# Counting edges below 49 bounds: seven comparisons and reductions over seven bounds each in place of 49 counts over one

## The edit

The 49 operations, each of which compared the 416 columns of `src_t` with one bound and summed the result as it went, become 14: seven comparisons of `src_t` with seven bounds at once (`compare`, 7 x 416 = 2912 elements in a partition) and seven reductions of the result (`count`). They share one buffer `lower` of [128, 7, 416]; a comparison waits until the reduction before has read it. The comparisons stand in turns 50 to 56 and the reductions in turns 51 to 57, where the single counts stood in turns 12 to 60. Within a turn they come behind `mark`, `add` and `bias` and ahead of the parts of the node update.

```diff
-            FIRST_BOUND = 12
+            PART = 7
...
-            bounds, lower = tmp("bounds", [P, NB]), tmp("lower", [P, 2, T])
+            bounds, lower = tmp("bounds", [P, NB]), tmp("lower", [P, PART, T])
...
-            below_made = sem("below_made")
+            lowered, below_made = sem("lowered"), sem("below_made")
...
+                def compare(n):
+                    hold(dve, below_made, n)
+                    dve.tensor_tensor(lower[:, :, :], src_t[:, :].unsqueeze(1).to_broadcast([P, PART, T]),
+                                      bounds[:, n * PART:(n + 1) * PART].unsqueeze(2).to_broadcast([P, PART, T]), ALU.is_lt).then_inc(lowered, 1)
+
                 def count(n):
-                    hold(dve, below_made, n - 1)
-                    dve.tensor_scalar(lower[:, n % 2, :], src_t[:, :], float(BUCKET * n), 0.0, ALU.is_lt, ALU.add,
-                                      accum_out=below[:, n:n + 1]).then_inc(below_made, 1)
+                    dve.wait_ge(lowered, n + 1)
+                    dve.tensor_reduce(below[:, n * PART:(n + 1) * PART], lower[:, :, :], AX.X, ALU.add).then_inc(below_made, 1)
...
-                    if t in range(FIRST_BOUND, FIRST_BOUND + NB):
-                        count(t - FIRST_BOUND)
+                    if t in range(51, 51 + NB // PART):
+                        count(t - 51)
+                    if t in range(50, 50 + NB // PART):
+                        compare(t - 50)
```

## The program it belongs to

```python
# layer 1: a message per edge, summed per target node
m_input = jnp.concatenate([x[src], x[dst], edge_attr_64], axis=-1)
h = relu(m_input @ W1 + b1)
messages = relu(h @ W2 + b2)
agg = segment_sum(messages, dst, num_segments=N)
updated = x + relu(agg @ Wn + bn)
x = layernorm(x + layer_norm(updated, gamma, beta))
...
# layer 3: weighted rows, summed per source node (rows = src, cols = dst)
side = segment_sum(edge_weight[:, None] * x[dst], src, num_segments=N)
x = layernorm(x + (x + 3 * side) / 4)
```

## Baseline

| | before |
|---|---|
| median of 3 runs | 2994.92 us (2993.89 to 3004.34) |
| profiled execution: time, span | 2994.92 us, 2993.1 us |
| busy in the span | PE 71%, PEld 58%, DVE 56%, ACT 26%, POOL 59% |
| mean granted TensorE clock | 0.66 |
| message stage: first gather issued, last addition of sums | 947.4 us, 1490.7 us |
| 49 counts (L1525) | first at 1025.7 us, last at 1268.3 us |

### Profiler output for the unedited kernel

How to read it: one execution, slowest core, us unless ns; L and a number is a source line. 1 busy time by engine, 2 the same in 40 slices (tenths; PEclk the granted TensorE clock), 3 DMA queues, 4 the chain that set the end, 5 groups by cost and what they waited for, 6 DMA issues and landing times. The chain is left out here.

```text
span 2993.1 us, 38713 instructions
## 1 busy us (share of the span) xinstructions
PE 2121.4 (71%) x10463; PEld 1743.4 (58%) x10463; DVE 1661.9 (56%) x4127; ACT 785.2 (26%) x2380; POOL 1751.3 (59%) x1742
## 2 busy tenths in 40 slices
PE   5448888888675889999834777777654756666377
PEld 2337777777664778778723666666643433434277
DVE  4257777777412343442434666666767855555366
ACT  2356666665122334334300000000000000000044
POOL 3477777770002777777537777776053777777700
PEclk9655555555556999999965555555566666666689
DMA  5755555550102333333224444444002222222165
GB/s 203 256 147 148 149 149 146 142 141 19 36 18 65 95 85 99 82 100 99 72 82 130 136 134 135 135 135 127 11 16 61 84 84 83 82 84 81 60 217 174
DMA packets 246429, 321.84 MB, mean 108 GB/s; under 512 B 107278, under 2 KB 162339, under 8 KB 244869
## 3 DMA queue, kind: packets, MB, share of 16 engines
q0 software_dynamic: 66560, 163.90, 19.4%
q1 hardware_dynamic: 179621, 155.13, 17.5%
HBM read 257.89 MB, written 62.55 MB: 107 GB/s over the span
## 5 line engine op out<-in xcount | busy, mean ns | idle before, releaser
L1251 POOL DMA_INDIRECT e_gathered<-msg_src_table,src_idx x416 | 402.0, 966 | 276.2 <-POOLq L365 149.7
L622 POOL DMA_INDIRECT e_gathered<-rel_src_table,rel_idx x416 | 431.2, 1037 | 180.3 <-issue 123.1
L2359 POOL DMA_INDIRECT rows_by_src<-e_weighted,e_row x416 | 418.5, 1006 | 162.2 <-issue 107.3
L1676 POOL DMA_INDIRECT e_kv<-kv_table,e_idx x416 | 420.9, 1012 | 125.9 <-issue 124.8
L1723 PE MATMUL e_ps_q<-e_window,e_spread 64*128 64x128 f32 x832 | 215.1, 438 | 112.9 <-DMA e_window<-q_table 69.4
L665 PE MATMUL e_ps_r<-e_window,e_spread 64*128 64x128 f32 x832 | 215.3, 438 | 76.7 <-DMA e_window<-rel_dst_table 37.7
L679 PE MATMUL e_ps_a<-e_typed,e_rel 128*128 128x72 f32 x832 | 206.1, 430 | 80.1 <-DVE e_typed L807 80.1
L1723 PEld LDWEIGHTS e_ps_q<-e_window,e_spread 64*128 64x128 f32 x832 | 185.2, 325 | 128.9 <-DMA e_window<-q_table 94.2
L679 PEld LDWEIGHTS e_ps_a<-e_typed,e_rel 128*128 128x128 f32 x832 | 185.1, 328 | 105.3 <-DVE e_typed L807 88.8
L665 PEld LDWEIGHTS e_ps_r<-e_window,e_spread 64*128 64x128 f32 x832 | 185.1, 325 | 101.1 <-issue 60.0
L1512 DVE TENSOR_TENSOR e_shifted<-e_ps_m,e_b 128x512 f32<-128x512 f32 x104 | 71.8, 690 | 293.1 <-PE e_ps_m L1347 283.8
(11 more groups left out here) (437 smaller groups left out, 4525.2 us busy)
## 6 DMA issues: line engine op xcount, KB each, us to landing
n_rows<-rows_by_src SPq DMA_DIRECT2D x26, 1032.0 KB
e_offsets<-group_offsets SPq DMA_DIRECT2D x208, 128.0 KB
e_keys<-tile_keys SPq DMA_DIRECT2D x104, 128.0 KB
e_window<-rel_dst_table SPq DMA_DIRECT2D x416, 32.0 KB
e_mixed<-in_edge_attr_dram SPq DMA_DIRECT2D x103, 128.0 KB
rel_src_table<-t_up SPq DMA_DIRECT2D x5, 2560.0 KB
e_gathered<-rel_src_table,rel_idx POOLq DMA_INDIRECT x416
e_gathered<-msg_src_table,src_idx POOLq DMA_INDIRECT x416
```

The source lines that it names most:

```text
L622: pool.indirect_dma_start(gathered[:, q % GS, j, :], None, rel_table, bass.IndirectOffsetOnAxis(ap=rel_idx[:, q * J + j:q * J + j + 1], ax ...
L1251: pool.indirect_dma_start(gathered[:, q % GS, j, :], None, msg_table, bass.IndirectOffsetOnAxis(ap=src_idx[:, q * J + j:q * J + j + 1], ax ...
L1676: pool.indirect_dma_start(kv[:, slot, j, :], None, kv_table, bass.IndirectOffsetOnAxis(ap=idx[:, half, k * J + j:k * J + j + 1], axis=0)). ...
L2359: pool.indirect_dma_start(in_order, bass.IndirectOffsetOnAxis(ap=row[:, q // 2 % RS, q % 2 * J + j:q % 2 * J + j + 1], axis=0), weighted[: ...
```

## Expected

It took VectorE's long turns, which make TensorE wait in the message stage, to set the time: 2994.9 + 18.4 - 4 = 3009.3 us, plus about 1 us for clock, so 3010 us, 8 in 10 between 3001 and 3018.

## Timing with the edit

The edit cost 0.70% of the run time.

| | before | after |
|---|---|---|
| median, both measured side by side | 2996.88 us (6 runs) | 3019.24 us (3014.41 to 3021.68, 6 runs) |
| ratio, 95% interval | | 1.0070 (1.0053 to 1.0087): slower by 0.7% |
| message stage: first gather issued to last addition of sums | 947.4 to 1490.7, 543.3 us | 949.3 to 1512.8, 563.5 us |
| 416 gather instructions on GpSimd, busy | 402.0 us | 421.0 us |

The ratio stands for about 21 us, and the message stage grew by 20.2 us.

What follows compares the result with a forecast made beforehand.

Steps and rivals of the forecast that it cites:

- Duration of the new operations: Message stage, VectorE: each comparison or reduction over 2912 elements costs about 3.1 us, read from operations over 5096 elements.
- Delay by VectorE's turns: Message stage, turns 51 to 56: TensorE waits for VectorE's last addition in turns with pairs, 18.4 us in all.
- VectorE's idle time, 4.53 us before most bias additions: Message stage: VectorE has time left, idling 4.53 us for TensorE's result before most bias additions.
- About 1 us for a lower clock: TensorE after the new waits: a lower granted clock adds about 1 us.
- Gathers as an unchanged supply: Message stage: GpSimd's gathers take about as long as TensorE's work per 512 edges; no term for slower gathers.
- 4 us given back at waits for gathers: Message stage after the pairs: TensorE runs groups back to back, its gaps waiting for gathers returning about 4 us.
- The other side, 2998 us: Message stage: six gather buffers and later gather waits absorb most delay; ends at 2998 us, no difference; same 0.46.

Runs made afterwards that it cites:

- VectorE's load alone: Changed kernel with 14 unused 3.18 us reductions as its pairs in turns 50 to 57, single counts in turns 1 to 49; ratio 1.0068 against the kernel before.

## Looking back

### Why the prediction missed a second cause, and where it held

The prediction said 3010 us, slower, from one cause: VectorE's turns become longer than TensorE's. The ratio 1.0070 (1.0053 to 1.0087) on the 2994.92 us of before is 3015.9 us, within its range of 3001 to 3018; the measured median of 3019.24 us lies 1.2 us above it, beside a kernel before that measured 2996.88 us. That one cause came so near is partly luck: the second cause, enough for 16.6 us by itself, ran beside the first and added little.

**The main cause.** The message stage is 20.2 us longer because two things happen at once, and each alone nearly makes the whole. VectorE's 6.4 us more a turn, beside normalisations, keep TensorE waiting: with reductions in place of the comparisons, so that no gather was held, the kernel was slower by a factor of 1.0068 and the stage by 18.7 us (that kernel also has the single counts in earlier turns, which alone gave 1.0008 and 4.2 us). And each comparison, with two inputs in SBUF, holds one gather instruction of GpSimd until it is over: with the same comparisons in early turns, where VectorE has time, the factor was 1.0064 and the stage 16.6 us longer, and with reductions in their places 1.0001 and 0.5 us. Together they gave 1.0070 and 20.2 us. The delays run beside each other and are not added: TensorE, late anyway, finds most of the late gathers ready when it comes. Behind the turns with the pairs, its products with gathered rows waited 3.0 us for them before and 0.5 us after the change.

**Duration of the new operations: right.** 3.1 us each were read from operations of 5096 elements; they measured 3.18 us.

**Delay by VectorE's turns: right in size.** Forecast 18.4 us by the end of the turns with pairs. With VectorE's load alone, TensorE's product with `w2` for the group of turn 60 came 17.7 us later than before, counted from the first gather. The single steps were less exact: 5.9 and 7.6 us came with the two normalisations, forecast as 5.6 and 6, and then 0.4 us where 2.7 were forecast. After the change it was 19.7 us later; the rows are TensorE's timeline before and after:

```profile
1266.56 1.06 PE L1347 MATMUL e_ps_m<-e_w,e_hidden 128*128 128x128 f32 x8
```

```profile
1288.22 1.06 PE L1347 MATMUL e_ps_m<-e_w,e_hidden 128*128 128x128 f32 x8
```

That is 21.66 us, less 1.9 us by which the stage began later.

**VectorE's idle time, 4.53 us before most bias additions: misread.** It is about that before 15 of the 104, in turns with a projection on TensorE. In plain turns it is 2.38 us, as in this row of the kernel before. The forecast delays lie in turns with a normalisation or a projection, so the sum does not hang on it.

```profile
1400.65 0.69 DVE L1512 TENSOR_TENSOR e_shifted<-e_ps_m,e_b 128x512 f32<-128x512 f32 x1 [2.38 <-PE e_ps_m L1347]
```

**About 1 us for a lower clock: very likely too small.** From 1220 to 1268 us TensorE's granted clock was 0.96 before and 0.75 after, and work that takes 1.08 us at the higher clock took 1.94 at the lower. With just one reduction of 3.18 us a turn in turns 50 to 56, its waits beside the normalisations grew by 4.5 us in all, but it fell 9.7 us behind; there the clock from 1220 to 1250 us was 0.77, against 0.94 before. How much of it would have gone into waits anyhow was not tried. The 18.4 us have no term for it and agree with a measured 17.7 that holds it, so this agreement too is partly luck.

**Gathers as an unchanged supply: wrong.** The prediction took GpSimd's gather instructions as going on at their pace, whatever VectorE runs. Seven of them took 2.80 to 3.69 us in place of 0.94, and all together 421.0 us in place of 402.0. The trace of before already shows it on a small scale. An operation with two SBUF inputs (`z` times `gamma`) held a gather for 1.57 us, while an operation with no input that writes 128x3712 elements held none. So writing much isn't what holds a gather:

```profile
1215.77 0.83 DVE L1559 TENSOR_TENSOR e_r<-e_z,e_gamma 128x640 f32<-128x640 f32 x1
1215.84 1.57 POOL L1251 DMA_INDIRECT e_gathered<-msg_src_table,src_idx  x1 [0.30 <-issue]
```

```profile
948.04 3.15 DVE L1580 MEMSET agg<- 128x3712 f32 x1 [12.12 <-issue]
948.62 0.94 POOL L1251 DMA_INDIRECT e_gathered<-msg_src_table,src_idx  x1 [0.30 <-issue]
```

The Trainium skill bears on it (SBUF — State Buffer, Who interferes with whom): an instruction of VectorE with two inputs in SBUF contends with one of GpSimd that reads SBUF, and on this chip a reduction never contends. The same page (SBUF: two separate sides) says that whoever comes second is blocked until the first is over. The trace agrees where the gather comes second, 2.96 us beside the comparison and 0.94 beside the reduction. In the other order it shows no block: the comparison that began at 1218.20 us, 0.21 us into a gather, took 3.19 us, no longer than the rest. The section on who interferes with whom also reports that `tensor_tensor` did not stall a DMA issued from GpSimd, and infers why; for the indirect gathers of this kernel the measurement says otherwise. They read their row numbers from SBUF (`src_idx`); that this is what makes the difference was not tried.

**4 us given back at waits for gathers: wrong.** From the product for the group of turn 60 to the one for the last group TensorE took 220.3 us before (1266.6 to 1486.9) and 220.8 after (1288.2 to 1509.0): on balance nothing came back. The held gathers are not the reason, for with no gather held it was 221.2 us (1284.0 to 1505.2), so the term fails by itself. The gaps at the products were 3.0 us before, not 4, and 0.5 us after. With VectorE's load alone, 2.2 us did come back where TensorE had waited for gathers before the change (about 1410 us), but the two normalisations around that place took 2.7 us. TensorE waited longer there for VectorE: 3.32 and 3.37 us in place of 2.51 and 2.44 us. Behind the longer wait its products ran at the lower clock. The timelines at the last normalisation within the edges show it, first before, then with VectorE's load alone:

```profile
1437.10 1.08 PE L1356 MATMUL e_ps_a<-e_mixed,e_message 128*128 128x64 f32 x8 [2.44 <-DVE agg L1521]
1438.01 1.10 PE L1335 MATMUL e_ps_h<-e_rhs,e_lhs 128*128 128x512 f32 x2
1438.95 1.05 PE L1340 MATMUL e_ps_h<-ident,e_gathered 128*128 128x128 f32 x8
```

```profile
1453.87 1.11 PE L1357 MATMUL e_ps_a<-e_mixed,e_message 128*128 128x64 f32 x8 [3.37 <-DVE agg L1522]
1454.78 2.02 PE L1336 MATMUL e_ps_h<-e_rhs,e_lhs 128*128 128x512 f32 x2
1456.59 1.82 PE L1341 MATMUL e_ps_h<-ident,e_gathered 128*128 128x128 f32 x8
```

From the start of the first to the start of the third it took 1.85 us before and 2.72 here. By these rows, time that was counted as slack had kept the next wait short and the clock up.

**The other side, 2998 us, did not come.** It needed six gather buffers to absorb the delay. GpSimd did go on without a pause after the change (with VectorE's load alone it waited 5 us for free buffers). But TensorE then had its own work to catch up with, at 3.98 us a group and 6.2 us in projection turns.

### What to carry to other kernels

Work moved onto an engine with idle time has to fit the gap of each turn, not the stage's average: here the gaps were mostly 2.4 to 4.5 us, and pairs of 6.4 us beside normalisations made the stage 18.7 us longer, while the same reductions one a turn in early turns cost nothing. Before a long two-input VectorE operation is put beside indirect gathers, look at the gather instructions in the timeline: if GpSimd issues them back to back and sets the pace, the time they are held is lost to the stage: 14.5 us of longer gather instructions came with a stage 16.1 us longer. Two causes of the same size can hide behind each other; taking one away then shows hardly any gain, and only runs with each alone tell them apart.

### What the runs showed of the hardware

A gather instruction that met a comparison of 128x2912 elements with two SBUF inputs took up to 3.77 us in place of 0.94, and beside a one-input reduction of the same 2912 elements it kept 0.94 us. In the kernel before, the other VectorE operations sort the same way. Take the gathers issued at least 0.1 us after the start of such an operation and 0.25 us before its end. The 8 of them beside one with two SBUF inputs took 1.10 us or more. The 28 beside one with at most one SBUF input took 0.95 us at most: a comparison with one bound, the bias addition (its other input is in PSUM), a reset of 3712 columns. The first moment is an exception. A gather issued 0.04 us after the start of a comparison took 0.94 us, and it was the next one that was held.

TensorE's clock fell to its lower level, 1.2 GHz of 2.4, behind the long waits: behind 7.84 us of waiting, eight products took 1.94 us that take 1.08 at full clock, and in the stretch from 1238 to 1254 us after the change the granted clock was 0.68, and 1.00 in the same stretch before. It is the third number from the end of the row, which is the one after the change:

```profile
1238.00:1254.00 16.00, 8.16 (x39) 6.97 (x39) 15.86 (x28) 2.85 (x5) 12.96 (x11) 0.68 0.24 61
```
